# Orders laid anew on every engine, and the first seven and last six turns written out

**Profile.** The page is one execution under the profiler, slowest core; times in us unless marked ns, Lnnn a source line. Parts: engine busy times, 40 slices in busy tenths (PEclk is TensorE's granted clock), DMA queues, the critical chain, the costliest instruction groups (busy, mean ns, idle before and its releaser), DMA issues.

```text
span 1405.9 us, 28980 instructions
## 1 busy us (share of the span) xinstructions
PE 1340.6 (95%) x11692; PEld 623.7 (44%) x11692; DVE 1066.0 (76%) x2428; ACT 876.3 (62%) x1192; POOL 423.0 (30%) x795
## 2 busy tenths in 40 slices
PE   5679999999999999999999999999999999999995
PEld 4334444444444444444444444444444444444432
DVE  5368777788787788878778887777888777787753
ACT  2346666666766666666666666666667666665653
POOL 3222323233322323332332333233233323221113
PEclk9789999999999999999999999999999999999998
DMA  4000000000000000000000000000000000000000
GB/s 93 6 9 10 6 9 13 14 13 14 12 7 9 13 14 13 14 7 12 9 14 13 13 13 6 13 9 13 13 13 14 6 9 13 13 5 6 5 5 8
DMA packets 40750, 17.67 MB, mean 13 GB/s; under 512 B 34726, under 2 KB 40102, under 8 KB 40552
## 3 DMA queue, kind: packets, MB, share of 16 engines
q1 hardware_dynamic: 39928, 14.74, 4.2%
q10 hardware_dynamic: 688, 1.07, 0.4%
HBM read 10.72 MB, written 4.06 MB: 11 GB/s over the span
## 4 chain that ended last, share of the span: by engine, by line
PE 70%; DVE 25%; ACT 2%; issue 1%; DMA 1%; POOL 0%; ACTq 0%; SPq 0%; POOLq 0%; DVEq 0%
DVE mx L617 15%; PE psum L864 14%; PE psum L914 13%; PE psum L854 12%; PE psum L925 8%; PE psum L947 4%; PE psum L875 4%; DVE sn L640 3%; PE psum L830 3%; PE psum L959 3%; PE psum L1031 2%; PE psum L887 2%; PE psum L1013 1%; PE psum L937 1%; PE psum L824 1%
## 5 line engine op out<-in xcount | busy, mean ns | idle before, releaser
L617 DVE TENSOR_REDUCE mx<-psum 128x4 f32<-128x992 f32 x256 | 295.1, 1181 | 70.1 <-PE psum L887 70.0
L328 POOL TENSOR_TENSOR tanh<-kq 128x28 f32<-128x28 f32 (+8 forms) x283 | 133.6, 472 | 599.7 <-PE psum L959 588.5
L360 ACT ACTIVATE prob<-psum 124x992 f32<-124x992 f32 x256 | 254.2, 1007 | 53.1 <-PE psum L864 52.1
L347 ACT ACTIVATE hid<-psum 128x992 f32<-128x992 f32 x256 | 248.3, 996 | 36.8 <-PE psum L854 35.0
L864 PE MATMUL psum<-g,nst 64*124 64x496 f32 x1024 | 261.1, 599 | 6.2 <-DMA g<-mneg 3.3
L854 PE MATMUL psum<-n2st,w 64*128 64x496 f32 x1024 | 259.5, 606 | 5.4 <-DVE mx L617 2.5
L914 PE MATMUL psum<-hid,w 128*64 128x496 f32 x1024 | 238.7, 588 | 2.3 <-ACT hid L347 2.1
L925 PE MATMUL psum<-prob,nn 124*64 124x496 f32 x1024 | 232.5, 585 | 0.4 <-DVE cen L559 0.4
L311 POOL TENSOR_TENSOR yw<-yw 124x512 f32<-124x512 f32 x64 | 86.5, 1351 | 364.3 <-DVE yw L606 364.3
L366 ACT ACTIVATE ut<-psum 128x496 f32<-128x496 f32 x128 | 74.7, 584 | 160.5 <-PE psum L925 160.0
L354 ACT ACTIVATE yt<-psum,b 128x496 f32<-128x496 f32 x128 | 85.5, 668 | 72.3 <-PE psum L914 72.3
(11 more groups left out here) (116 smaller groups left out, 1608.5 us busy)
## 6 DMA issues: line engine op xcount, KB each, us to landing
xt<-in_xT SPq DMA_DIRECT2D x32, 128.0 KB, 2.1
xin<-in_x SPq DMA_DIRECT2D x32, 128.0 KB, 3.3
out<-res SPq DMA_DIRECT2D x32, 124.0 KB
const<-in_const SPq DMA_DIRECT2D x1, 524.0 KB, 6.0
hid<-in_W1T ACTq DMA_DIRECT2D x1, 512.0 KB, 8.0
w<-in_W2T SPq DMA_DIRECT2D x1, 512.0 KB
g<-mneg SPq DMA_DIRECT2D x32, 15.5 KB
den<-ut SPq DMA_DIRECT2D x32, 15.5 KB
```

Of the source, the lines that this page charges most:

```text
L328: last = nc.gpsimd.tensor_tensor(t[:, :, 0:r + 1], q[:, :, 0:r + 1], k[:, 0:rows, r:r + 1].broadcast_to([128, rows, r + 1]), ALU.add)
L347: nc.scalar.activation(hid[:, e % 4, :, :], banks_of(f"l1_{e}")[:, :, 0:PAIR], ACT.Relu).then_inc(drained[f"l1_{e}"], 1)
L360: nc.scalar.activation(prob[0:HALF, i % 4, :].rearrange("p (k n) -> p k n", k=2), banks_of(f"s{i}")[0:HALF, :, 0:PAIR], ACT.Exp).then_inc( ...
L617: V.tensor_reduce(to[:, :, 2 * four:2 * four + 2, b], banks_of(f"mx{i}")[:, :, 0:PAIR].rearrange("p r (k s) -> p r k s", k=2), AX.X, ALU.m ...
```

**Starting point.**

| | before |
|---|---|
| time, median of 3 (us) | 1407.36 (1406.57 to 1408.33) |
| profiled execution: time, span (us) | 1407.83, 1405.9 |
| TensorE (PE) busy over the span | 1340.6 us, 95% |
| VectorE (DVE) | 1066.0 us, 76% |
| ScalarE (ACT) | 876.3 us, 62% |
| GpSimd (POOL) | 423.0 us, 30% |
| PE busy in 0 to 42, 42 to 84, 84 to 126 us | 23.95, 31.18, 34.56 us |
| granted TensorE clock in the same | 1.00, 0.76, 0.88 |
| PE busy in 714 to 756 us | 41.61 us, clock 1.00 |
| PE busy in 1344 to 1386, 1386 to 1406 us | 37.54, 7.88 us |

**Computes.**

```python
h = tok_ref(x, W_qry, W_key, v, b)          # 9-row windows: tanh(qry + key + b) @ v, softmax, weighted sum
h = h + attn_ref(layernorm(h), WQ, WK, WV, Wout, bout)   # 8 heads, softmax over 248 tokens
h = h + ffn_ref(layernorm(h), Wg, bg, W1, b1, W2, b2)    # all 8 experts, top 2 weighted by softmax

def attn_ref(v, WQ, WK, WV, Wout, bout):
    q, k, val = (v @ WQ).reshape(B, S, H, C), (v @ WK).reshape(B, S, H, C), (v @ WV).reshape(B, S, H, C)
    A = softmax(einsum('bshc,bthc->bsth', q, k) * SCALE, axis=2)
    return einsum('bsth,bthc->bshc', A, val).reshape(B, S, H * C) @ Wout + bout
def ffn_ref(x, Wg, bg, W1, b1, W2, b2):
    gate = einsum('bsd,ed->bse', x, Wg) + bg
    s, i = top_k(gate, 2)
    combine = sum(softmax(s)[..., None] * one_hot(i, 8), axis=-2)
    for e in range(8):
        y = relu(x @ W1[e].T + b1[e]) @ W2[e].T + b2[e]
        out = out + combine[..., e:e+1] * y
```

**Change tried.** The steps of each engine are put in a new order within the turn: three TensorE steps move from the turn's end to the next turn's beginning (with their lags raised by one), some others change places, and seven steps get other PSUM banks. On VectorE `gate_weights` moves from behind `window_weights` to behind `softmax_shift`, `norm1` ahead of `gate_ranks`, and on ScalarE `gate_exp` and `norm1_cols` move ahead and `window_exp` back. Turns 7 to 31 run as a loop; the steps of the turns before and after are written out one by one for each engine, in orders of their own. `latest` takes the pair, and several waits become conditional on it; what they wait for is the same by the new order. The step functions' arithmetic is not changed. On SyncE the loads, the maxima, the denominators and the stores are ordered anew in the same manner.

The diff, cut; its parts are in this order: the TensorE steps and banks, ScalarE, VectorE, TensorE.

```diff
 PE_STEPS = [
-    ("agg", 2, 3, 1), ("rb1", 4, 0, 2), ("rb0", 4, 4, 2), ("kq", 0, 6, 2), ("s2", 3, 2, 2), ("s1", 3, 0, 2),
-    ("hn", 2, 4, 2), ("s3", 3, 6, 2), ("l1_2", 5, 2, 2), ("op", 4, 4, 1), ("l2_1", 5, 0, 1), ("av0", 3, 5, 1),
-    ("av1", 3, 7, 1), ("h2n", 4, 4, 2), ("l1_7", 5, 2, 2), ("l1_6", 5, 4, 2), ("nst", 2, 0, 2), ("l1_4", 5, 6, 2),
-    ("s4", 3, 2, 2), ("g1", 2, 4, 2), ("g0", 2, 6, 2), ("s7", 3, 0, 2), ("mx7", 2, 2, 2), ("sc", 1, 4, 1),
-    ("s5", 3, 6, 2), ("mx6", 2, 0, 2), ("mx1", 2, 4, 2), ("l2_3", 5, 3, 1), ("scn", 1, 7, 1), ("l2_2", 5, 0, 1),
-    ("av2", 3, 2, 1), ("mx0", 2, 0, 2), ("n2st", 4, 6, 2), ("s6", 3, 4, 2), ("mx5", 2, 2, 2), ("l1_1", 4, 6, 2),
-    ("mx4", 2, 0, 2), ("et", 1, 5, 1), ("l1_0", 4, 2, 2), ("mx3", 2, 6, 2), ("mx2", 2, 0, 2), ("av3", 3, 5, 1),
-    ("rp", 1, 4, 1), ("yn0", 5, 0, 2), ("yn1", 5, 5, 2), ("mt", 2, 7, 1), ("l2_0", 4, 4, 1), ("l1_5", 4, 2, 2),
-    ("l1_3", 4, 0, 2), ("s0", 2, 4, 2), ("gate", 4, 6, 2)]
-LAG = {step: lag for step, lag, _, _ in PE_STEPS}
+    ("l1_3", 5, 0, 2), ("s0", 3, 4, 2), ("gate", 5, 6, 2), ("agg", 2, 2, 1), ("rb1", 4, 0, 2), ("rb0", 4, 4, 2),
+    ("kq", 0, 6, 2), ("s2", 3, 2, 2), ("s1", 3, 0, 2), ("hn", 2, 4, 2), ("s3", 3, 6, 2), ("l1_2", 5, 2, 2),
+    ("op", 4, 5, 1), ("av0", 3, 4, 1), ("l2_1", 5, 0, 1), ("av1", 3, 7, 1), ("h2n", 4, 4, 2), ("nst", 2, 0, 2),
+    ("l1_7", 5, 2, 2), ("l1_6", 5, 4, 2), ("l1_4", 5, 6, 2), ("s4", 3, 2, 2), ("g1", 2, 4, 2), ("g0", 2, 6, 2),
+    ("s7", 3, 0, 2), ("mx7", 2, 2, 2), ("sc", 1, 5, 1), ("s5", 3, 6, 2), ("mx6", 2, 0, 2), ("mx1", 2, 4, 2),
+    ("l2_3", 5, 2, 1), ("scn", 1, 3, 1), ("l2_2", 5, 0, 1), ("av2", 3, 2, 1), ("mx0", 2, 0, 2), ("n2st", 4, 6, 2),
+    ("s6", 3, 4, 2), ("mx5", 2, 2, 2), ("l1_1", 4, 6, 2), ("mx4", 2, 0, 2), ("et", 1, 4, 1), ("l1_0", 4, 2, 2),
+    ("mx3", 2, 6, 2), ("mx2", 2, 0, 2), ("av3", 3, 5, 1), ("rp", 1, 4, 1), ("yn0", 5, 0, 2), ("yn1", 5, 5, 2),
+    ("mt", 2, 2, 1), ("l2_0", 4, 4, 1), ("l1_5", 4, 2, 2)]
+FIRST_STEPS = [
+    ("kq", 0), ("kq", 1), ("sc", 0), ("scn", 0), ("kq", 2), ("et", 0), ("rp", 0), ("agg", 0), ("hn", 0), ("nst", 0),
+    ("g1", 0), ("g0", 0), ("mx6", 0), ("mx7", 0), ("sc", 1), ("mx1", 0), ("scn", 1), ("mx0", 0), ("mx5", 0),
...
+LAST_STEPS = [
+    ("gate", 27), ("l1_3", 27), ("s0", 29), ("agg", 30), ("rb1", 28), ("rb0", 28), ("s2", 29), ("s3", 29),
...
 BANK = {step: bank for step, _, bank, _ in PE_STEPS}
-PLACE = {step: n for n, (step, _, _, _) in enumerate(PE_STEPS)}
-TURNS = PAIRS + 6
+BANKS = {step: banks for step, _, _, banks in PE_STEPS}
+FIRST_TURNS = 7
+PE_ORDER = (FIRST_STEPS + [(step, turn - lag) for turn in range(FIRST_TURNS, PAIRS) for step, lag, _, _ in PE_STEPS]
+            + LAST_STEPS)
+PLACE = {at: n for n, at in enumerate(PE_ORDER)}
...
+            keys_queries(0); window_tanh(0); keys_queries(1); window_exp(0); window_tanh(1); keys_queries(2)
+            norm1_cols(0); gram_out(0, 1); gram_out(0, 0); window_exp(1); keys_queries(3); maxima(0)
...
+            for turn in range(FIRST_TURNS, PAIRS):
                 stage(turn, 4, attn_sums, 2)
...
                 stage(turn, 3, scores_exp, 2)
                 stage(turn, 3, scores_exp, 1)
+                stage(turn, 3, scores_exp, 3)
                 stage(turn, 5, relu, 2)
-                stage(turn, 3, scores_exp, 3)
+                stage(turn, 5, expert_out, 1)
                 stage(turn, 3, attn_sums, 0)
-                stage(turn, 5, expert_out, 1)
                 stage(turn, 3, attn_sums, 1)
                 stage(turn, 4, h2_rows)
+                stage(turn, 2, norm1_cols)
                 stage(turn, 5, relu, 7)
                 stage(turn, 5, relu, 6)
-                stage(turn, 2, norm1_cols)
                 stage(turn, 5, relu, 4)
                 stage(turn, 3, scores_exp, 4)
                 stage(turn, 2, gram_out, 1)
                 stage(turn, 2, gram_out, 0)
                 stage(turn, 3, scores_exp, 7)
+                stage(turn, 5, gate_exp)
                 stage(turn, 3, scores_exp, 5)
-                stage(turn, 1, window_exp)
-                stage(turn, 5, gate_exp)
                 stage(turn, 5, expert_out, 3)
                 stage(turn, 5, expert_out, 2)
+                stage(turn, 1, window_exp)
...
+            score_rows(0); softmax_shift(0); softmax_norm(0); window_weights(0); band_weights(0); window_out(0)
+            centre1(0); variance1(0); norm1(0); set_up_products(); row_max(0, 7); score_rows(1); row_max(0, 6)
+            softmax_shift(1); row_max(0, 1); row_max(0, 0); softmax_norm(1); row_max(0, 4); row_max(0, 5)
+            window_weights(1); row_max(0, 3); row_max(0, 2); band_weights(1); window_out(1); centre1(1)
...
+            for turn in range(FIRST_TURNS, PAIRS):
+                stage(turn, 1, window_out)
+                stage(turn, 3, normalise, 1)
                 stage(turn, 3, normalise, 0)
                 stage(turn, 1, centre1)
                 stage(turn, 1, variance1)
+                stage(turn, 3, residual)
+                stage(turn, 1, norm1)
                 stage(turn, 4, gate_ranks)
-                stage(turn, 1, norm1)
-                if turn == 1:
-                    set_up_products()
-                stage(turn, 3, residual)
                 stage(turn, 3, centre2)
                 stage(turn, 3, variance2)
                 stage(turn, 3, norm2)
@@ -755,13 +876,13 @@
                 stage(turn, 0, score_rows)
                 stage(turn, 1, row_max, 6)
                 stage(turn, 0, softmax_shift)
+                stage(turn, 4, gate_weights)
                 stage(turn, 1, row_max, 1)
                 stage(turn, 0, softmax_norm)
                 stage(turn, 1, row_max, 0)
                 stage(turn, 1, row_max, 5)
                 stage(turn, 1, row_max, 4)
                 stage(turn, 0, window_weights)
-                stage(turn, 4, gate_weights)
                 stage(turn, 1, row_max, 2)
                 stage(turn, 1, row_max, 3)
                 stage(turn, 0, band_weights)
@@ -769,8 +890,14 @@
                 stage(turn, 4, weigh, 1)
                 stage(turn, 2, invert)
                 stage(turn, 3, gate_scores)
-                stage(turn, 0, window_out)
-                stage(turn, 2, normalise, 1)
...
+            row_max(31, 3); weigh(28, 0); weigh(28, 1); invert(30); normalise(30, 1); gate_scores(29)
+            normalise(30, 0); gate_ranks(29); residual(30); centre2(30); variance2(30); gate_weights(29); norm2(30)
+            weigh(29, 0); weigh(29, 1); invert(31); normalise(31, 1); normalise(31, 0); gate_scores(30)
+            residual(31); centre2(31); variance2(31); norm2(31); gate_ranks(30); gate_weights(30); weigh(30, 0)
+            weigh(30, 1); gate_scores(31); gate_ranks(31); gate_weights(31); weigh(31, 0); weigh(31, 1)
 
         @block.tensor
...
+            keys_queries(0); set_up(); keys_queries(1); window_scores(0); window_rows(0); keys_queries(2)
+            window_weights(0); window_spread(0); window_sum(0); h_rows(0); set_up_products(); norm1_cols(0)
+            gram(0, 1); gram(0, 0); row_max(0, 6); row_max(0, 7); window_scores(1); row_max(0, 1); window_rows(1)
+            row_max(0, 0); row_max(0, 5); row_max(0, 4); row_max(0, 3); window_weights(1); row_max(0, 2)
+            keys_queries(3); window_spread(1); maxima(0); set_up_experts(); window_sum(1); score(0, 0); score(0, 2)
...
+            for turn in range(FIRST_TURNS, PAIRS):
+                stage(turn, 5, layer1, 3)
+                stage(turn, 3, score, 0)
+                stage(turn, 5, gate)
                 stage(turn, 2, window_sum)
                 stage(turn, 4, inverses, 1)
                 stage(turn, 4, inverses, 0)
                 stage(turn, 0, keys_queries)
-                if turn == 0:
-                    set_up()
                 stage(turn, 3, score, 2)
                 stage(turn, 3, score, 1)
                 stage(turn, 2, h_rows)
-                if turn == 2:
-                    set_up_products()
                 stage(turn, 3, score, 3)
                 stage(turn, 5, layer1, 2)
                 stage(turn, 4, project)
+                stage(turn, 3, attend_sum, 0)
                 stage(turn, 5, layer2, 1)
-                stage(turn, 3, attend_sum, 0)
                 stage(turn, 3, attend_sum, 1)
                 stage(turn, 4, h2_rows)
+                stage(turn, 2, norm1_cols)
                 stage(turn, 5, layer1, 7)
                 stage(turn, 5, layer1, 6)
-                stage(turn, 2, norm1_cols)
                 stage(turn, 5, layer1, 4)
                 stage(turn, 3, score, 4)
                 stage(turn, 2, gram, 1)
...
+            attend_sum(31, 1); h2_rows(30); layer1(29, 7); layer1(29, 6); layer1(29, 4); score(31, 4); score(31, 7)
+            score(31, 5); layer2(29, 3); layer2(29, 2); attend_sum(31, 2); norm2_cols(30); score(31, 6)
+            layer1(30, 1); layer1(30, 0); attend_sum(31, 3); expert_rows(29, 0); expert_rows(29, 1); layer1(30, 5)
```

(106 more changed lines are left out.)

119 lines of the change are left out of this document (90 added, 29 removed), and 39 rows, old and new, of tables (FIRST_STEPS, LAST_STEPS).

**After the run.** The kernel now needs 1.4% less time.

The changed kernel took 1389.34 us, the median of 4 runs (1383.15 to 1396.56), against 1406.96 us before (1406.41 to 1408.33): a ratio of 0.9864, 95% interval 0.9839 to 0.9889. It is 1.4% faster. Timed once more in another session, it took 1383.75 us (5 runs, 1382.71 to 1384.64) against 1407.10 us, a ratio of 0.9838, 95% interval 0.9825 to 0.9852. The profiled execution took 1383.15 us with a span of 1381.4 us, where before had 1407.83 and 1405.9 us. The two profiles are thus 24.5 us apart, more than the medians of the first session (17.6 us).

A forecast was written before the change was run, and what follows sets the result against it. TensorE was taken to set the time mid-run, VectorE close behind and pacing one stretch of each turn. The sum was 1407 - 13 (loop) - 5 (head) - 3 (tail) = 1386 us, 8 times in 10 between 1370 and 1402.

The forecast's parts named there:

- the loop: Middle turns: gate weights moved ahead of VectorE's wait for GpSimd give about 0.5 us a turn, 13 us over 25 turns.
- the head: First turns: keys and queries of pairs 1 and 2 no longer delay pair 0's window sums; 5 us of 36 idle.
- the tail: Last turns: gate operations leave the place before normalising, and TensorE gets expert layers in between; 3 us.
- the moves named for the head: Keys and queries of pairs 1 and 2 leave pair 0's chain: 1.16 us, and about as much once more.
- The step that failed: VectorE's 1.81 us multiply into sn waits for GpSimd's last addition; gate weights ahead of it use time lost there anyway.
- The last two maxima: VectorE's last two row maxima of a turn come 0.75 us earlier; about 0.5 us of this reaches the turn.
- The way to the other side: GpSimd's additions hold the gate weights too, some 1.5 us a turn, about 1437 us; chance of slower 0.14.

**Why the prediction was right, and where it was not.**

The forecast was 1386 us, between 1370 and 1402, faster with a chance of 0.80. The kernel took 1389.34 us (ratio 0.9864, interval 0.9839 to 0.9889), and 1383.75 us when timed again. In the two profiles the saving was 24.5 us where the sum had 21: the loop gave 15.0 (forecast 13), the head 8.0 (5) and the tail 1.5 (3). That the total came so close is in part luck: the loop's term had about the right size for a wait that it put down to the wrong engine, the moves named for the head gave 0.6 us at the first pair's tokens, and the tail's gain lies in another place than forecast.

**The main cause.** A turn is the distance between two of ScalarE's copies of a pair's maxima, one a pair. Each turn of about 41 us has a stretch of some 11 us in which VectorE's row maxima pace TensorE. It begins with the window's softmax, whose last part is the multiply into the tile sn. The four small gate-weight operations (0.75 us) stood between the third and fourth of the five maxima behind sn. The change puts them ahead of that series, where VectorE waits anyway. With only this moved in the kernel before (and their exponential ahead on ScalarE), the turn fell from 41.22 to 40.81 us and the median time from 1407.05 to 1398.74 us; with only this put back in the changed kernel, it rose from 40.66 to 41.10 us and the span by 9.6 us, of the 24.5 us between the profiles. The forecast gave this move 13 us over 25 turns. The loop's whole gain is 0.56 us a turn, 15.0 us from the fourth to the last pair. With the gate weights put back the same distance was 1147.4 us (1308.71 - 161.28), in the changed kernel 1136.5 (1299.02 - 162.50), so 10.9 of the 15.0 us are theirs.

**The step that failed: what VectorE waits for there.** The forecast took the 1.81 us of the multiply into sn for the lost time, since it ends just as GpSimd's last addition ends. GpSimd does hold it: with the additions of three of the nine window rows left out, they end before it starts and it takes 0.23 us. The Trainium skill (SBUF — State Buffer, "Who interferes with whom") says that a VectorE instruction with two SBUF inputs contends with a GpSimd instruction that reads SBUF; the trace agrees, with 1.81 against 0.23 us. But the turn then fell only from 41.22 to 41.05 us. The maximum behind sn needs a block that TensorE computes only after the 1.83 us of the attention sum av2, and VectorE waited 1.09 us for it once sn was short. Moving the gate weights as well, with nothing holding sn, took the turn to 40.66 us. With the gate weights put back in the changed kernel sn took 0.63 us and VectorE waited 1.10 us for ScalarE's window exponential instead, and the turn was 41.10 us. In every one of these kernels TensorE started the block 3.37 to 3.38 us after VectorE started the softmax's shift, its first step on the window's scores. So the time that the gate weights fill is a wait for TensorE's order; GpSimd's hold, or ScalarE's exponential, covers most of the same wait. Only some 0.4 us of the hold lay beyond it (the maximum started 0.86 us behind the block's start with the hold and 0.44 us without), and 0.17 us of that reached the turn.

**The size of it.** The last two maxima were to come 0.75 us earlier. They came 0.46 us earlier, measured from the softmax's shift, because VectorE then waits 0.22 us for the fourth maximum's block. 0.44 us of this reached the turn, close to the 0.5 forecast. Another 0.12 us a turn comes from the loop's other moves, which the forecast gave nothing. Where they act is read from the traces and wasn't tried alone: the transposes of the projected tokens and of the normalised rows now stand side by side, and three expert layers follow unbroken in 2.55 us, where they took 1.80 and 0.89 us on either side of a transpose. With the transposes this stretch takes 3.10 us before and 2.96 after.

**The head.** 5 us were forecast, 8.0 us measured in the profiles (0.5 of them ahead of the first pair's copy of maxima). The forecast took 1.16 us off for the keys and queries of pair 2 and as much for pair 1. Pair 1's were early already. Without pair 2's, pair 0's tokens are turned 1.4 us earlier (27.32 against 28.75 us), but 0.8 us of this was there before the chain reached pair 2's place (sn starts at 21.63 against 22.46 us), so 0.6 us are left for the move: the copy of the window's sum, 0.42 us, now stands in the chain where the keys and queries hid it. What was not seen is pair 1: its tokens are turned 4.0 us earlier (65.25 against 69.20 us), as its own window sum, the keys and queries of pair 3 and one score block no longer stand ahead of them, 3.3 us in all, and the set-up of the experts before ends 0.7 us earlier. At pair 1's copy of maxima the difference is 5.7 us (87.72 against 93.45).

Not all of it is the order. In a profile of the kernel before with only the gate weights moved, whose steps up to there are the same and in the same order, that copy came at 90.79 us, 2.7 us earlier than in the profile of before. TensorE's granted clock was at its lower level, 1.2 GHz, for 27.3 us of that head, for 30.7 us of before's (between 48 and 104 us), and for 23.9 us of the changed kernel's (between 46 and 94 us). From 81 to 97 us TensorE had been busy for 9.5 us before and 12.5 after, and from 97 to 117 us the clock averaged 0.86 and 1.00. What the clock alone gives wasn't tried. With the changed loop run over all turns and nothing written out, 6.7 us of the head's gain were gone; its clock was low for 30.7 us too, so how much of the 6.7 us is the order and how much the clock is open.

**The tail.** 3 us were forecast and 1.5 us measured, 1.7 against the loop without written-out turns. The forecast wanted the gate operations out of the way so that the last pair is normalised and projected earlier. VectorE's chain of weighing, inverses and normalising no longer stops TensorE, but the projection comes 42.2 us behind the last pair's copy of maxima, where it came 41.4 us behind it. The 1.5 us lie after the projection, where 1.66 us of an expert's second layer no longer stand ahead of the last pair's tokens; its own expert layers follow one another through ScalarE as before.

**The way to the other side.** The forecast's way to a slower kernel, some 1437 us, was that GpSimd holds the gate weights until its additions end, as it does sn, at 1.5 us a turn. They were held little: 0.31 and 0.35 us for the two with two SBUF inputs, against 0.17 and 0.19 us in the old place.

**What to carry to other kernels.**

A long instruction is not yet a cost. Before its time is counted, ask what the next instruction on its engine needs and when that comes; here 1.58 us less of sn gave 0.17 us of the turn, as its successor waited for TensorE. Small work that stands inside a series which paces another engine costs part of its time each turn, here 0.39 to 0.44 of 0.75 us; for the same work ahead of the series, where the engine waits for its first input, no cost was seen. And where a pipeline of many turns is filled and emptied by leaving steps out, an order written for these turns alone is worth a look: here TensorE idled 36 us of the first 126, and 4.5 to 8.1 us of the head went with such an order, the clock's part in it included. A head in which the clock changes should be profiled more than once before its gain is put down to an order.

**What the runs showed that was not expected.**

sn waited through more than one GpSimd instruction. Before, it stood from 737.15 to 738.96 us, past the starts of GpSimd's additions at 737.44, 738.00 and 738.24, and ended with the last of them. The same multiply in pair 0 got through in 0.45 us with additions running on both sides of it, and the two gate weights in the middle of the row of additions in 0.31 and 0.35 us. The Trainium skill (SBUF — State Buffer, "Summary: rules for kernel authors") says that where VectorE has two SBUF inputs while GpSimd reads SBUF, the one that issues second blocks until the first finishes. The 0.45 us agree with one addition; 1.81 us, through additions of 0.3 to 0.65 us, are longer than any one of them, and here the measurement decides. What lets an instruction through at one place and not at another wasn't tried.
